# Attention scores on two 64-row tiles of TensorE, transposed scores ahead of the max scores

## The diff under test

Heads 0 and 1 of a group lie on rows 0 to 63, heads 2 and 3 on rows 64 to 127. Four of the six products ("lead", 64 rows) make the max scores. The transposed scores take two accumulating jobs a head: the lead rows, and the other two products with now two rows of the maximum ("rest", 34 rows). A half of a unit issues its four transposed-score jobs, then its two max jobs, which lie on different row tiles. The values carry their column of ones in place, so GpSimd's copies into a ring of value slots go. The loops over chunks are unrolled. The max jobs of a stage are 1,024 where they were 1,044. Operand loads are twice as many, each half as large.

```diff
-Q_PART = (0, 0, 1, 0, 2, 1)
-K_PART = (0, 1, 0, 2, 0, 1)
+Q_PART = (0, 0, 1, 1, 0, 2)
+K_PART = (0, 1, 0, 1, 2, 0)
+LEADING = 4
+SHIFT = 2
+LOW = HPG // 2
+VE = HD + 1
...
+    def tile_of(tile):
+        p, low = divmod(tile, 2)
+        h, r = divmod(p, TPC * C)
+        qt, kc = divmod(r, C)
+        return h + (0 if low else LOW), qt, kc
...
+    def lead_rows(h):
+        return slice(64 * (h // LOW), 64 * (h // LOW) + LEADING * HD)
+    def rest_rows(h):
+        return slice(64 * (h // LOW), 64 * (h // LOW) + (NPROD - LEADING) * HD + SHIFT)
...
-                def scores(at, u, half, n):
-                    pe.wait_ge(exp_done, 2 * (n * U + u) + half + 1)
-                    for h in (2 * half, 2 * half + 1):
-                        last = pe.matmul(ps[:, E_BANK + h, :], k6[0:AUG, bass.ds(at[0] + h * S + u * P, P)],
-                                         q6[0:AUG, bass.ds(at[1] + h * S, CH)], start=True, stop=True)
-                    last.then_inc(qk_ready, 1)
+                def score(n, u, h, rest):
+                    rows = rest_rows(h) if rest else lead_rows(h)
+                    at_k, at_q = column(n, h, rest, u * P), column(n, h, rest, (n % C) * CH)
+                    return pe.matmul(ps[:, E_BANK + 2 * (h % LOW) + h // LOW, :], k6[rows, at_k:at_k + P],
+                                     q6[rows, at_q:at_q + CH], start=not rest, stop=bool(rest))
...
+                def element(e):
+                    n, tile = ring(e)
+                    bank = M_BANK + e % M_BANKS
+                    if e >= M_BANKS:
+                        pe.wait_ge(max_free, e - M_BANKS + 1)
...
+                    pe.matmul(ps[:, bank, :], q6[lead_rows(h), at_q:at_q + P], k6[lead_rows(h), at_k:at_k + CH],
+                              start=True, stop=True).then_inc(max_ready, 1)
...
-                    for u in range(U):
-                        elements(1)
-                        for half in range(2):
-                            if u < U - 1:
-                                scores(here, u + 1, half, n)
-                            else:
-                                scores(ahead, 0, half, n + 1)
-                            elements(1 + half + (u == U - 1 and half == 1))
-                        products(u, n)
+                for g in range(NC * U):
+                    n, u = divmod(g, U)
+                    if u == 0:
+                        pe.wait_ge(mrow_in, 32 * (n + 1))
+                    if e < RING and ring(e)[1] is None:
+                        element(e)
+                        e += 1
+                    more = e < RING
+                    for half in range(2):
+                        low, high = half, half + LOW
+                        if g >= 1:
+                            pe.wait_ge(exp_done, 2 * g + half - 1)
+                        score(n, u, low, 0)
+                        score(n, u, high, 0)
+                        score(n, u, low, 1)
+                        score(n, u, high, 1).then_inc(qk_ready, 1)
+                        for _ in range(2 if more else 0):
+                            element(e)
+                            e += 1
+                    if g >= 1:
+                        products(g - 1)
+                products(NC * U - 1)
```

More of the change, by code:

```diff
@@ L77, in build, with ring, block_of @@
     assert S % CH == 0 and U > LEAD and C % 2 == 0
[L79 to L83, removed]
-    counts = {}
+    NT = HPG * TPC * C
+    RING = NC * (NT + 1)
+    RING_PRO = NT + 4 * LEAD + 1
+    GROUP_IN = 16 * 2 * 2 * NPROD
+    counts = {}
+    def ring(e):
+        first = NT + MT_LAG
+        if e < first:
+            return divmod(e, NT)
+        if e == RING - 1:
+            return NC - 1, None
+        turned, r = divmod(e - first, NT + 1)
+        return (turned, None) if r == 0 else divmod(first + turned * NT + r - 1, NT)
+    def tile_of(tile):
[7 more added lines that the diff above has]
+        return slice(64 * (h // LOW), 64 * (h // LOW) + (NPROD - LEADING) * HD + SHIFT)
+    def block_of(hg, rest):
+        return ((hg % 2) * 2 + rest) * LOW * S
     with ExitStack() as ctx:
@@ L117, in build @@
         k6 = sb("k6", [P, 2 * HPG * S], BF16)
-        v_ring = sb("v_ring", [P, VSLOTS, HPG, 2 * HD])
         pmax = sb("pmax", [P, HPG * TPC * C])
         negm = sb("negm", [P, 2, HPG * TPC])
-        mparts = sb("mparts", [P, 3 * HPG * TPC], BF16)
-        mrow = sb("mrow", [3 * HPG, CH], BF16)
+        mparts = sb("mparts", [P, SHIFT * HPG * TPC], BF16)
+        mrow = sb("mrow", [SHIFT * HPG, CH], BF16)
         rden = sb("rden", [P, KT, H])
@@ L132, in build @@
         R = HT * CH
-        work = sb("work", [P, 6 * R])
+        VW = KT * H * VE
+        work = sb("work", [P, 5 * R + VW + HD])
         assert KT * D <= R and HPG * S <= 2 * R
@@ L142, in build @@
         prob = region(4, 2 * HPG * CH).rearrange("p (s h q) -> p s h q", s=2, h=HPG)
-        v_all = region(5).rearrange("p (t d) -> p t d", d=D)
+        v_words = region(5, VW + HD)
+        v_all = v_words[:, 0:VW].rearrange("p (t h e) -> p t h e", h=H, e=VE)
         ksb = sb("ksb", [P, 2, CH])
@@ L157, in build @@
         qsq = st_words[:, 2 * CH:4 * CH].rearrange("p (a t) -> p a t", a=2)
-        xn_late = x_next = v_all
+        xn_late = x_next = region(5).rearrange("p (t d) -> p t d", d=D)
         hn = region(0).rearrange("p (t d) -> p t d", d=D)
@@ L204, in build @@
         qk_ready, exp_done = sem("qk_ready"), sem("exp_done")
-        v_slot, pv_done, o_copied = sem("v_slot"), sem("pv_done"), sem("o_copied")
+        v_ones, pv_done, o_copied, attn_done = (sem(n) for n in ("v_ones", "pv_done", "o_copied", "attn_done"))
         max_ready, max_free, m_step = sem("max_ready"), sem("max_free"), sem("m_step")
@@ L223, in build @@
         NCONST = 24
-        def group_loaded(s, hg):
-            return 32 * NPROD * (s * (HG - 1) + hg + 1)
         def waited(eng):
@@ L271, in load_rows @@
             def load_rows(op, scr, parts, hg, t0, t1, loaded):
-                first = (hg % 2) * HPG * S
                 for r in range(NPROD):
[L275 to L278, removed]
+                    for pair in range(2):
+                        row = 64 * pair + HD * (r % LEADING)
+                        first = block_of(hg, r // LEADING)
+                        head = (hg * HPG + pair * LOW) * HD
+                        sp.dma_start(
+                            op[row:row + HD, first:first + LOW * S].rearrange("d (h t) -> d h t", h=LOW)[:, :, t0:t1],
+                            scr[parts[r], head:head + LOW * HD, t0:t1].rearrange("(h d) t -> d h t", h=LOW),
+                        ).then_inc(loaded, 16)
             def load_operands(hg):
@@ L321, in load_mrow @@
                 def load_mrow(ch):
[L323 to L326, removed]
+                    sp.wait_ge(mrow_ready, ch + 1)
+                    hg, c = divmod(ch, C)
+                    for pair in range(2):
+                        row = rest_rows(pair * LOW).stop - SHIFT
+                        first = block_of(hg, 1)
+                        sp.dma_start(q6[row:row + SHIFT, first:first + LOW * S]
+                                     .rearrange("r (h t) -> r h t", h=LOW)[:, :, c * CH:(c + 1) * CH],
+                                     mrow[pair * SHIFT * LOW:(pair + 1) * SHIFT * LOW, :]).then_inc(mrow_in, 16)
                 load_mrow(0)
                 for hg in range(HG):
-                    with sp.Fori(0, C if hg < HG - 1 else C - 1) as c:
+                    for c in range(C if hg < HG - 1 else C - 1):
                         load_mrow(hg * C + c + 1)
                     if hg + 2 < HG:
-                        sp.wait_ge(qk_ready, 2 * U * (s * NC + (hg + 1) * C))
-                        sp.wait_ge(ops_loaded, group_loaded(s, hg + 1))
+                        sp.wait_ge(qk_ready, 2 * U * (hg + 1) * C)
+                        sp.wait_ge(ops_loaded, GROUP_IN * (hg + 1))
                         load_operands(hg + 2)
@@ L342, in _ @@
                     ffn(b * 2 + layer)
-                sp.wait_ge(pv_done, (b + 1) * 2 * NC * U + VSLOTS)
+                sp.wait_ge(attn_done, (b + 1) * 2)
                 load_x((b + 1) % B)
@@ L356, in _ @@
         def _(gp):
-            gp.memset(ln_shift[:, :], -LN_RANGE * math.log(2.0))
-            gp.memset(v_ring[:, :, :, HD:2 * HD], 1.0).then_inc(pool_setup, 1)
+            gp.memset(ln_shift[:, :], -LN_RANGE * math.log(2.0)).then_inc(pool_setup, 1)
             gp.wait_ge(pool_setup, 1)
-            gp.memset(k6[ROWS:AUG, :], 1.0).then_inc(pool_setup, 1)
+            gp.memset(v_words[:, VW:VW + HD], 0.0).then_inc(pool_setup, 1)
             gp.wait_ge(pool_setup, 2)
+            by_half = k6[:, :].rearrange("p (g a t) -> p g a t", g=2, a=2)
+            for pair in range(2):
+                row = rest_rows(pair * LOW).stop - SHIFT
+                gp.memset(by_half[row:row + SHIFT, :, 1, :], 1.0).then_inc(pool_setup, 1)
+                gp.wait_ge(pool_setup, 3 + pair)
```

(177 more changed lines are left out.)

12 lines of the change are left out of this document (removed).

## The program it belongs to

```python
def heads(W, b):                      # 16 heads of 16 features
    y = x @ W.T + b
    return y.reshape(Bsz, Nn, H, hd).transpose(0, 2, 1, 3)
q, k, v = heads(Wq, bq), heads(Wk, bk), heads(Wv, bv)
q_norm = q / jnp.linalg.norm(q, axis=-1, keepdims=True)
q_scaled = (q_norm + query_embedding[None]) * jax.nn.softplus(temperature)[None]
attn = jnp.einsum('bhqd,bhkd->bhqk', q_scaled, k) / math.sqrt(hd)
attn = jax.nn.softmax(attn, axis=-1)
h = jnp.einsum('bhqk,bhkd->bhqd', attn, v)
```

## The kernel as it stood

| what | before |
|---|---|
| time, median of 3 runs | 8139.45 us (8139.35 to 8140.6) |
| span of the profiled execution | 8135.9 us |
| PE busy | 7474.9 us (92%) |
| DVE busy | 6744.1 us (83%) |
| ACT busy | 4717.9 us (58%) |
| POOL busy | 900.5 us (11%) |
| chain that ended last | PE 79%, DVE 13%, issue 5%, ACT 2% |

### Profiler output for the unedited kernel

How to read it: one execution, slowest core, us unless ns; L and a number is a source line. 1 busy time by engine, 2 the same in 40 slices (tenths; PEclk the granted TensorE clock), 3 DMA queues, 4 the chain that set the end, 5 groups by cost and what they waited for, 6 DMA issues and landing times.

```text
span 8135.9 us, 156523 instructions
## 1 busy us (share of the span) xinstructions
PE 7474.9 (92%) x38944; PEld 2787.7 (34%) x38944; DVE 6744.1 (83%) x12151; ACT 4717.9 (58%) x5823; POOL 900.5 (11%) x2307
## 2 busy tenths in 40 slices
PE   6999889999799987999979998799997999879998
PEld 2333353333333345333333334533333333453333
DVE  8999758997899965999789996599978999669997
ACT  2666534666366653566636665356663666525666
POOL 2000111000200011100020001110002000110000
PEclk8999999999899998999989999899998999989999
DMA  3110011110311001111031100101103110020110
GB/s 98 16 16 0 1 35 28 16 16 11 73 16 16 0 1 45 18 16 16 11 73 16 16 0 1 52 11 16 16 12 72 16 16 0 1 59 4 19 12 21
DMA packets 131868, 179.16 MB, mean 22 GB/s; under 512 B 15296, under 2 KB 112960, under 8 KB 131648
## 3 DMA queue, kind: packets, MB, share of 16 engines
q1 hardware_dynamic: 131648, 176.58, 11.5%
HBM read 116.23 MB, written 58.72 MB: 22 GB/s over the span
## 4 chain that ended last, share of the span: by engine, by line
PE 79%; DVE 13%; issue 5%; ACT 2%; SPq 1%; DMA 0%; DVEq 0%; ACTq 0%
PE ps L1129 24%; PE ps L1140 24%; PE ps L1107 22%; DVE pmax L764 3%; PE ps L1041 3%; PE ps L1289 3%; DVE st_words L731 2%; PE ps L1228 1%; ACT work L490 1%; PE ps L1034 1%; PE ps L1209 1%; DVE x_res L847 1%; DVE st_words L734 1%; DVE st_words L922 1%; PE ps L1078 1%
## 5 line engine op out<-in xcount | busy, mean ns | idle before, releaser
L764 DVE TENSOR_REDUCE pmax<-ps 128x1 f32<-128x512 f32 x8352 | 5385.7, 687 | 563.4 <-PE ps L1129 545.9
L490 ACT ACTIVATE work<-ps 128x1024 f32<-128x1024 f32 x4096 | 3970.6, 1021 | 1870.4 <-PE ps L1107 1868.9
L1129 PE MATMUL ps<-k,work 96*128 (+1 forms) x8352 | 2894.2, 387 | 162.1 <-DMA k<-k_scr 64.8
L1107 PE MATMUL ps<-work,k 99*128 (+1 forms) x8192 | 2448.8, 381 | 35.5 <-issue 27.5
L1140 PE MATMUL ps<-work,v_ring 128*32 128x512 f32 x16384 | 2187.1, 606 | 6.0 <-ACT work L490 6.0
L1129 PEld LDWEIGHTS ps<-k,work 96*128 (+1 forms) x8352 | 806.9, 97 | 2625.3 <-issue 1510.5
L1107 PEld LDWEIGHTS ps<-work,k 99*128 (+1 forms) x8192 | 778.0, 98 | 911.8 <-ACT work L490 154.0
L404 POOL COPY v_ring<-work 128x64 f32 x2048 | 487.1, 238 | 5424.0 <-PE ps L1140 5419.3
L1140 PEld LDWEIGHTS ps<-work,v_ring 128*32 128x32 f32 x16384 | 322.6, 108 | 841.4 <-issue 837.6
L801 DVE RECIPROCAL rden<-ps 128x16 f32<-128x16 f32 x128 | 32.2, 251 | 316.0 <-PE ps L1209 315.0
L1078 PE MATMUL ps<-ident,st_words 128*128 128x128 f32 x256 | 56.2, 392 | 228.2 <-DVE st_words L734 228.2
(11 more groups left out here) (143 smaller groups left out, 4050.0 us busy)
## 6 DMA issues: line engine op xcount, KB each, us to landing
k<-k_scr SPq DMA_DIRECT2D x144, 256.0 KB, 8.5
work<-q_scr SPq DMA_DIRECT2D x144, 256.0 KB, 18.4
k_scr<-work SPq DMA_DIRECT2D x64, 384.0 KB, 2.7
q_scr<-work SPq DMA_DIRECT2D x64, 384.0 KB, 2.9
k<-k_scr SPq DMA_DIRECT2D x192, 64.0 KB, 2.6
work<-q_scr SPq DMA_DIRECT2D x192, 64.0 KB, 2.6
work<-in_x SPq DMA_DIRECT2D x20, 512.0 KB, 5.5
out<-x_res SPq DMA_DIRECT2D x16, 512.0 KB, 3.1
```

What stands on the lines that cost most here:

```text
L490: act.activation(prob[:, u % 2, 2 * half:2 * half + 2, :], ps[:, E_BANK + 2 * half:E_BANK + 2 * half + 2, :], ACT.Exp)\
L764: ve.tensor_reduce(pmax[:, tile:tile + 1], ps[:, bank, :], AX.X, ALU.max).then_inc(max_free, 1)
L1107: last = pe.matmul(ps[:, E_BANK + h, :], k6[0:AUG, bass.ds(at[0] + h * S + u * P, P)], q6[0:AUG, bass.ds(at[1] + h * S, CH)], start=True, ...
L1129: pe.matmul(ps[:, bank, :], q6[0:ROWS, bass.ds(at[1] + h * S + qt * P, P)], k6[0:ROWS, bass.ds(at[0] + h * S + kc * CH, CH)], start=True, ...
```

## On the chip

Run time went up by 3.3%.

The changed kernel takes 8407.85 us (median of 4, 8401.13 to 8413.75), the kernel before 8139.94 us beside it (median of 4, 8139.35 to 8140.6). The ratio is 1.033, with a 95% interval of 1.0315 to 1.0344: slower by 268 us. The profiled executions have spans of 8411.9 and 8135.9 us, 276 us apart.

What follows compares the result with a forecast made beforehand. TensorE was taken to bound the kernel where the change acts. 8139 + 113 (longer loop in units) - 29 (units now without max jobs) + 10 (loads) gave about 8,230 us, range 8,000 to 8,450 us.

Steps and rivals of the forecast that it cites:

- the mechanism in the units: In a unit, the second half's second max job waits for the first maximum's reduction, making a loop 0.06 us longer than today.
- the row tiles overlap: Jobs on different row tiles run at once: score jobs stay about 0.85 us a unit, max jobs fall to 0.43.
- the loop was forecast at 2.90 us: In a unit: 0.31 to the products, 1.00 products, 0.44 scores, 0.43 to the reduction, 0.67 reduction, 0.05 bank release.
- Sum: 8139 + 113 - 29 + 10: Whole kernel: time before, plus loop in 1,880 units, minus 40 units without max jobs, plus loads; about 8,230 us.
- 113 - 29 = 84 us: Attention units: 1,880 lose 0.06 us each, 113 us more; 40 without max jobs gain 0.72 each, 29 us less.
- The loads, forecast at 10 us from no row: Operand loads: more and smaller ones may cost 10 us.
- The way to the other side: In the units, 64 rows shorten the loop's steps; it turns in 2.70 us, time about 7,860 us; faster 0.31.

## Looking back

### Why the prediction was right in direction and wrong in size

It forecast 8,230 us (8,000 to 8,450), 91 us slower; the kernel is 268 us slower. The direction and the mechanism in the units (128 keys by 512 queries, 16 to a chunk) held. The size failed because a whole stretch had no term in the sum: the opening of each stage, from its first max-score job to its first transposed score, in which max-score jobs alternate with the matmuls that make the values.

**The main cause: the order makes a loop through three banks.** In a unit, the fourth max job waits for the unit's first reduction; behind it in TensorE's order stand the products, the next four transposed scores and the next max jobs, whose reduction closes the loop. It turns in 2.92 us in the trace. Putting one max job back ahead of the scores, with all else of the new attention kept, took the kernel from 8407.85 to 7672.85 us: a plain unit fell from 2.93 to 2.48 us and the reductions ran without a wait. So the order, a half's transposed scores ahead of both its max jobs, costs 735 us, and without that cost the row-tiled kernel is 467 us faster than the kernel before, its slower opening included. That is why the change lost. Where the 276 us between the two profiled executions lie is another question: 184 of them are in the openings.

**What held:** the row tiles overlap (four score jobs, two of 64 rows and two of 34, in 0.45 us; two 99-row jobs took 0.44 us before), and the loop was forecast at 2.90 us, where 2.92 us were measured. The Trainium skill says, in "TensorEngine Tiling (Array Packing)", section PSUM Bottleneck, that tiling speeds TensorE up but not the emptying of PSUM, which may bound after a fourfold speed-up. The trace of the kernel with one max job put first agrees, on two row tiles: VectorE's reductions out of PSUM alone hold 62% of its chain.

**The step that failed: "Sum: 8139 + 113 - 29 + 10".** Against it the two traces have four terms, together 276 us:

- The opening, taken as unchanged without a reason given: 184 us. It grew from 53.7 to 76.6 us a stage at 1.2 GHz, where the kernel before was granted 2.4 GHz within 20 us (from 130 to 140 us the granted share is 1.00 before and 0.50 after). With the opening's max jobs alone put back on 96 rows the clock rose again, the opening fell to 53.4 us, and the kernel took 8223.99 us. With twice as many loads alone in the kernel before, TensorE idled as long ahead of the opening (13.15 us, 13.12 us in the changed kernel) and the clock rose all the same. So the 64-row jobs in the opening hold the clock down, not the gap. Whether it is the fewer rows or the changes of tiling beside the value matmuls stays open.
- The units behind the opening, forecast at 113 - 29 = 84 us: 34 us. A plain unit did lose 0.09 us (2.84 to 2.93 us), but of a chunk's 16 units the kernel before had two long ones (3.23 and 3.58 us), which became shorter (3.00 and 3.13 us). A chunk went from 46.50 to 47.11 us only, read from the starts of the products. Over the 14 chunks from the first products on that is 60 us more in the eight stages, where 113 were forecast for such units; the two ends of the stretch, in which five more units of a stage have no max job, took 26 us less, close to the 29 forecast.
- The loads, forecast at 10 us from no row: cut in two alone, in the kernel before, they cost 43 us, 41 of them outside the opening and the units. There the changed kernel lost 58 us; the cause of the other 17 us stays open.

With the opening on 96 rows the kernel came to 8223.99 us, close to the forecast 8,230 us. That closeness is luck: the units were forecast 50 us too dear, and the loads with all else outside the attention 48 us too cheap.

**The way to the other side**, a loop of 2.70 us and 7,860 us, did not come: the pieces of the loop are no shorter (0.32, 1.00, 0.45 and 0.41 us where 0.31, 1.00, 0.44 and 0.43 were reckoned). It takes another order to get there, and then the unit is 2.48 us.

### What to carry to other kernels

When a faster engine feeds another through a few banks, follow one bank around in the order in which the instructions are issued: what stands between a bank's release and its next fill is the loop, and moving one short job ahead of a long stretch can be worth more than making all jobs shorter (735 us here). When matmuls are made smaller, also look at the thin stretches of the program, where TensorE is not the bottleneck: there the granted clock may not come back, and the matmuls beside them then take twice as long (four value matmuls 2.07 us here, 1.03 us at the full clock). Half as large and twice as many loads are not free where one queue issues them ahead of the first use (43 us here).

### What the runs showed of the hardware that was not expected

- With 64-row max jobs between full-array value matmuls the clock stayed at 1.2 GHz for about 80 us, in one run with TensorE recorded as busy for 10.00 us in 10 (jobs one behind the other on one row tile). With the same count of jobs on 96 rows it rose within 20 us. A busy TensorE in the records, where the ends of matmuls are modelled, did not mean a full clock. In the units, between column-tile products, 64-row jobs ran at the full clock.
- Giving TensorE each max job of the opening twice made the kernel 81 us faster than the changed kernel (8327.0 us), for the clock rose.
- A reduction of 128x512 is recorded at 0.68 us, but fed without a gap twelve of them take 7.54 us, 0.63 us each: neighbours overlap. The price from rows in which the engine waits, 0.65 us, was too high.
